# First layer of a four-layer graph kernel: two programs joined into one, scatters by half groups between gathers

**Profiler page.** The page is one execution under the profiler, slowest core; times in us unless marked ns, Lnnn a source line. Parts: engine busy times, 40 slices in busy tenths (PEclk is TensorE's granted clock), DMA queues, the critical chain, the costliest instruction groups (busy, mean ns, idle before and its releaser), DMA issues. The chain is left out here.

```text
span 4358.8 us, 50493 instructions
## 1 busy us (share of the span) xinstructions
PE 2700.6 (62%) x13582; PEld 1957.1 (45%) x13582; DVE 2757.7 (63%) x6187; ACT 1837.3 (42%) x3614; POOL 2827.0 (65%) x2477
## 2 busy tenths in 40 slices
PE   7894789799999995444599870038300025544692
PEld 4554689754444443333599750025200014444461
DVE  5458975433333336888788787789347982355891
ACT  4550000035555556989633136653125664322241
POOL 6734766635555556740377588777788877775376
PEclk9897998899999996555699985569755556565796
DMA  9994468743333336989899689984479972232351
GB/s 350 405 387 57 71 135 231 208 152 137 137 135 137 137 117 257 347 329 349 309 402 406 181 182 356 352 292 117 68 161 291 360 262 53 77 104 84 103 172 58
DMA packets 401335, 922.89 MB, mean 212 GB/s; under 512 B 88471, under 2 KB 171818, under 8 KB 401082
## 3 DMA queue, kind: packets, MB, share of 16 engines
q1 hardware_dynamic: 218114, 701.96, 43.7%
q0 software_dynamic: 155232, 164.95, 17.7%
q10 hardware_dynamic: 27736, 53.12, 3.3%
HBM read 547.43 MB, written 374.83 MB: 212 GB/s over the span
## 5 line engine op out<-in xcount | busy, mean ns | idle before, releaser
L1687 PE MATMUL conv_psum<-conv_room,l_rows 128*128 128x256 f32 (+3 forms) x784 | 239.9, 451 | 361.4 <-DVE conv_room L1726 324.1
L767 POOL DMA_INDIRECT h<-l_rows,l_oi x196 | 341.7, 1744 | 183.7 <-DMA h<-l_rows,l_oi 77.8
L1579 POOL DMA_INDIRECT l_rows<-x1n,far_end x196 | 219.9, 1122 | 272.7 <-POOLq L262 213.2
L1671 POOL DMA_INDIRECT u<-l_rows,sort_own x196 | 320.4, 1635 | 94.3 <-issue 54.9
L1231 ACT ACTIVATE mlp_act<-mlp_p_z,t,a 128x512 f32<-128x512 f32 x392 | 283.4, 773 | 230.3 <-PE mlp_p_z L1271 230.3
L1671 POOL DMA_INDIRECT x<-l_rows,sort_own x196 | 339.2, 1731 | 62.8 <-issue 61.3
L1271 PE MATMUL mlp_p_z<-mlp_hT,W1T 128*128 128x512 f32 x784 | 370.4, 595 | 1.6 <-DVE mlp_hT L1183 1.6
L1280 PE MATMUL mlp_p_z<-mlp_act,W2T 128*128 128x512 f32 x784 | 368.8, 593 | 0.0
L1510 PE MATMUL out_p_r<-ident,out_rb 128*128 128x128 f32 x784 | 192.8, 427 | 265.8 <-ACT out_rb L1489 265.8
L1196 DVE BATCH_NORM_STATS2 mlp_stats<-mlp_z 128x512 f32 (+1 forms) x196 | 135.7, 693 | 340.0 <-ACT mlp_z L1242 340.0
L1687 PEld LDWEIGHTS conv_psum<-conv_room,l_rows 128*128 128x128 f32 x784 | 144.9, 195 | 452.2 <-issue 365.6
(11 more groups left out here) (346 smaller groups left out, 7817.3 us busy)
## 6 DMA issues: line engine op xcount, KB each, us to landing
h<-prep_xb ACTq DMA_DIRECT2D x98, 512.0 KB, 7.5
l_arena<-h SPq DMA_DIRECT2D x98, 512.0 KB, 6.1
mlp_hb<-h SPq DMA_DIRECT2D x98, 512.0 KB, 3.6
z_t<-mlp_z POOLq DMA_DIRECT2D x98, 512.0 KB, 2.9
out_zb<-z_t SPq DMA_DIRECT2D x98, 512.0 KB, 6.6
x1n<-out_y SPq DMA_DIRECT2D x98, 512.0 KB, 5.5
base_qb<-x1n SPq DMA_DIRECT2D x98, 512.0 KB, 6.9
u<-base_ub SPq DMA_DIRECT2D x98, 512.0 KB, 5.7
```

The lines of the kernel that those rows point to most:

```text
L767: pool.indirect_dma_start(table, bass.IndirectOffsetOnAxis(ap=oi[:, e:e + 1], axis=0), rows[:, e, :], None, compute_op=ALU.add).then_inc(a ...
L1579: pool.indirect_dma_start(rows[:, e, :], None, table, bass.IndirectOffsetOnAxis(ap=g["far_end"][:, 1, e:e + 1], axis=0)).then_inc(arrived[ ...
L1671: pool.indirect_dma_start(self.table, at, self.rows[:, e, :], None, compute_op=ALU.add).then_inc(self.added[c], 16)
L1687: last = nc.tensor.matmul(self.p_T[s][:, n * P:self.SPAN], rows[:, w * self.CW + n, :], self.same[s][:, self.BLOCK[n]:self.BLOCK[n + 1]], ...
```

**Starting point.**

| what | value |
|---|---|
| median of three runs | 4363.7 us |
| the profiled execution, its own time | 4360.53 us |
| its span in the trace | 4358.8 us |
| mean granted TensorE clock over the span | 0.775 of full speed |
| first gather starts, last gather starts | 17.7 us, 272.8 us |
| a gather, from issue to landing, median (min, max) | 5.8 us (4.9, 7.0) |
| DMA share and rate, 100 to 300 us | 1.02 to 1.03, 403 to 412 GB/s |
| DMA share, 350 to 550 us | 0.26 to 0.45 |
| first scatter starts | 355.1 us |
| GpSimd busy in 450 to 500 us, 22 instructions | 36.18 us |
| PE busy of 50 us, from 50 to 300 us | 41.1 to 47.2 us |
| DVE busy of 50 us, from 350 to 600 us | 45.0 to 48.6 us |

**Reference program.**

```python
x = x + _L0(x), layernorm; then layers 1, 2 and 3 in the same way   # in short

def _L0(x, src, dst, edge_attr, We, be, W1, b1, g1, beta1, W2, b2, g2, beta2, eps):
    msg = relu(x[src] + edge_attr @ We.T + be)                  # 25000 x 128
    agg = segment_sum(msg, dst, num_segments=x.shape[0])
    h = (1.0 + eps) * x + agg                                   # 100000 x 128
    h = relu(_bn(h @ W1.T + b1, g1, beta1)) @ W2.T + b2         # _bn: moments over all nodes
    return relu(_bn(h, g2, beta2))
```

**Patch.** The two programs become one. GpSimd gathers the first 16 windows, then goes window by window: it scatters the first four columns of a window, gathers four columns of the window 15 ahead, scatters the last three columns, gathers three. After the twelve windows that have gathers between, only scatters are left. The rows are kept in a ring of 16 windows. Each half of a window is summed by itself, and waits for the half before it to land. The copy of `x` is issued within the first 56 groups instead of one chunk a group; a scatter also waits until the rows that it adds to are stored (`fill_need`). TensorE's and VectorE's work of both programs is interleaved by group; the sort pauses from group 56 to 98. The column sums are now a column of ones in the moments' matmul (`with_one`), and not VectorE's additions. `UNPACK` of the sorted lists is at chunk 60 instead of chunk 10. Names `raw`, `no_edge` and the rooms of SBUF and PSUM are rearranged to fit.

```diff
-def prepare(nc, g):
+def first_sum_and_norm(nc, g):
+    RING = g["L0_RING"]                  # 16 windows
+    EARLY = RING * WIN // 2              # 56
+    HALVES = ((0, 4), (4, WIN))
+    SORT_FIRST, SORT_PAUSE = 10, EARLY
+    UNPACK = 60
+    def sort_clock(t):
+        if SORT_FIRST <= t < SORT_PAUSE:
+            return t - SORT_FIRST
+        return t - GROUPS + SORT_PAUSE - SORT_FIRST if t >= GROUPS else -1
+    def fills(t):
+        return range(-(-CHUNKS * t // EARLY), -(-CHUNKS * (t + 1) // EARLY)) if t < EARLY else range(0)
         @block.sync
-            for m in range(CHUNKS):
...
-                sp.dma_start(xb[l][0:r, :], g["node_rows"](g["x"], m, r)).then_inc(x_in[l], 16)
+            for t in range(GROUPS):
+                for m in fills(t):
+                    load_x(m)
...
+                if t % WIN == 0 and t:
+                    load_keys(t // WIN * 2)
+                if t % WIN == 3:
+                    load_keys(t // WIN * 2 + 1)
-            sp.wait_ge(sums_ready, WINDOWS)
+            sp.wait_ge(need_ready, 1)
+            sp.wait_ge(ones_in, 1)
             for m in range(CHUNKS):
                 wait(sp, h_used, m - SLOTS + 1)
-                wait(sp, acc_ready, m - SLOTS + 1)
                 sp.wait_ge(added, sp.value_load(g["need"][0:1, m:m + 1], min_val=16 * WIN, max_val=16 * EC))
-                sp.dma_start(hb[l], hv[m, :, :]).then_inc(h_in[l], 16)
+                sp.dma_start(with_one[l][:, :, 0:D], hv[m, :, :].rearrange(...)).then_inc(h_in[l], 16)
         @block.gpsimd
-            for t in range(GROUPS):                       # in prepare
-                wait(pool, arrived[r], 32 * (t // WIN))
-                for c in two: pool.indirect_dma_start(rows[:, 2 * t + c, :], None, g["x"], ...)
-            for w in range(WINDOWS):                      # in first_sum_and_norm
-                pool.wait_ge(oi_ready, 2 * w + 2)
-                pool.wait_ge(sums_ready, w + 1)
-                wait(pool, added, 16 * WIN * w)
-                for e in range(w * WIN, (w + 1) * WIN):
-                    pool.indirect_dma_start(table, ..., rows[:, e, :], None, compute_op=ALU.add).then_inc(added, 16)
+            def gather(e):
+                t = e // 2
+                if e % 2 == 0:
+                    wait(pool, arrived[t % WIN], 32 * (t // WIN))
+                wait(pool, added, 16 * WIN * (e // WIN - RING + 1))
+                pool.indirect_dma_start(column(0, e), None, g["x"], ...).then_inc(arrived[t % WIN], 16)
+            def scatter(w, k):
+                c0, c1 = HALVES[k]
+                if k == 0:
+                    pool.wait_ge(oi_ready, 2 * w + 2)
+                    turns = pool.value_load(fill_need[0:1, w:w + 1], min_val=16, max_val=16 * (CHUNKS // SLOTS))
+                    for l in range(SLOTS):
+                        pool.wait_ge(stored[l], turns)
+                    nc.gpsimd.tensor_tensor(gate[:, w + 1:w + 2], gate[:, 0:1], gate[:, 0:1], ALU.add)
+                pool.wait_ge(sums_ready, 2 * w + k + 1)
+                wait(pool, added, 16 * (w * WIN + c0))
+                for c in range(c0, c1):
+                    e = w * WIN + c
+                    pool.indirect_dma_start(table, ..., column(w, c), None, compute_op=ALU.add).then_inc(added, 16)
+            for e in range(RING * WIN):
+                gather(e)
+            pool.wait_ge(need_ready, 1)
+            pool.wait_ge(zero_out, 48)
+            for w in range(WINDOWS):
+                for k in two:
+                    scatter(w, k)
+                    if 0 < w <= WINDOWS - RING:
+                        for c in range(*HALVES[k]):
+                            gather((w + RING - 1) * WIN + c)
         @block.tensor
+            for t in range(GROUPS + 2):
+                if t < GROUPS:
+                    message(t)
+                    if t + 1 < GROUPS:
+                        turn(t + 1)
+                    degrees(t)
+                    turn_sort(t)
+                if t % WIN == 5 and t < GROUPS:
+                    window_sums(t // WIN * 2)
+                if t % WIN == 1 and t >= WIN:
+                    window_sums(t // WIN * 2 - 1)
+            pe.wait_ge(deg_ready, 1)
             for m in range(CHUNKS):
+                turn_sort(GROUPS + m)
                 for j in range(J):
-                    last = nc.tensor.matmul(p_mom[:, 0:D], h, h, ...)
+                    last = nc.tensor.matmul(p_mom, with_one[l][0:r, j, 0:D], with_one[l][0:r, j, :], ...)
         @block.vector
+            for t in range(GROUPS):
+                ...                                       # hot_lo, hot_hi of two columns, as before
+                if t % WIN == 3:
+                    compare_keys(t // WIN * 2)
+                if t % WIN == 6:
+                    compare_keys(t // WIN * 2 + 1)
+                sort_on(t)
...
-                    add = nc.vector.tensor_tensor(acc[m % 2][0:r, :], acc[m % 2][0:r, :], hb[l][0:r, :], ALU.add)
```

More of the change, by code:

```diff
@@ L226, in first @@
                 return early.enter_context(nc.sbuf_tensor(name, shape, dt))
-            l0_rows = first("l0_rows", [P, EDGE_COLS, D])
+            L0_RING = 16
+            l0_rows = first("l0_rows", [P, L0_RING * WIN, D])
             WeT = first("WeT", [P, 2 * D])
@@ L275, in block @@
         return self.ctx.enter_context(self.nc.Block())
-def prepare(nc, g):
[L281 to L284, removed]
+def first_sum_and_norm(nc, g):
+    N, E, DE, NPAD = g["N"], g["E"], g["DE"], g["NPAD"]
+    EC, GROUPS, CHUNKS, NCOLS = g["EDGE_COLS"], g["GROUPS"], g["CHUNKS"], g["NCOLS"]
+    keys, ident, rows, table = g["keys"], g["ident"], g["l0_rows"], g["h_all"]
+    moments, W1T = g["moments"], g["W1T"]
     WINDOWS = EC // WIN
+    SLOTS = 7
+    assert CHUNKS % SLOTS == 0
     LAST_EDGES = E - (WINDOWS - 1) * SPAN
@@ L290, in prepare, with column, pair @@
     PARTS = 3
-    with Scope(nc, "prep") as sc:
+    HI = min(NCOLS, 512)
+    assert P <= NCOLS
+    RING = g["L0_RING"]
+    EARLY = RING * WIN // 2
+    HALVES = ((0, 4), (4, WIN))
+    HALF_SPAN = 4 * P
+    at_block = [[sum((c1 - c0 - k) * P for k in range(n)) for n in range(c1 - c0 + 1)] for c0, c1 in HALVES]
+    HALF_N = N // 2
+    FLIPS = 7
+    SORT_FIRST, SORT_PAUSE = 10, EARLY
+    LINE_STEPS = 21
+    SORT_PREP = 32
+    turn_at, back_at = [], []
+    sort_time = LINE_STEPS
+    for q in range(FLIPS):
+        turn_at.append(sort_time)
+        back_at.append(sort_time + 1 + (q + 2) // 2)
+        sort_time = back_at[q] + 1 + 4
+    DECODED = sort_time + 1
+    UNPACK = 60
[5 more added lines that the diff above has]
+        return range(-(-CHUNKS * t // EARLY), -(-CHUNKS * (t + 1) // EARLY)) if t < EARLY else range(0)
+    def column(w, c):
+        return rows[:, (w * WIN + c) % (RING * WIN), :]
+    def pair(t):
+        a = 2 * t % (RING * WIN)
+        return rows[:, a:a + 2, :].rearrange("p c f -> p (c f)")
+    with Scope(nc, "l0") as sc:
         two = range(2)
@@ new lines, in first_sum_and_norm @@
+        raw_zero, raw_in, sort_step, turned, turned_back, decoded, lists_out, lists_in = (
+            sc.sem(n) for n in ("raw_zero", "raw_in", "sort_step", "turned", "turned_back", "decoded", "lists_out",
+                                "lists_in"))
+        sort_ready, own_ready, packed, unpacked, eps_out = (
+            sc.sem(n) for n in ("sort_ready", "own_ready", "packed", "unpacked", "eps_out"))
+        key_in = [sc.sem(f"key_in{s}") for s in two]
+        h_in = [sc.sem(f"h_in{l}") for l in range(SLOTS)]
@@ L342, in prepare @@
+        ones_ready, added, ones_in = (sc.sem(n) for n in ("ones_ready", "added", "ones_in"))
+        same_ready, oi_ready, summed, sums_ready, h_used, dve_step, pe_step, std_ready = (
+            sc.sem(n) for n in ("same_ready", "oi_ready", "summed", "sums_ready", "h_used", "dve_step", "pe_step",
+                                "std_ready"))
         block = sc.block()
         NPARAM = 16
+        hv = g["chunked"](g["h_t"])
+        filled = [xb[:, l, 0:W] for l in range(SLOTS)]
+        with_one = [xb[:, l, :].rearrange("p (j f) -> p j f", f=D + 1) for l in range(SLOTS)]
@@ new lines, in first_sum_and_norm @@
+        buf_by_row, sorted_by_row, buf_by_col, sorted_by_col = [], [], [], []
+        buf, done = 0, SORT_PREP
+        for k in range(1, 9):
+            buf, done = (buf + 1 + k) % 2, done + 1 + 2 * k
+        for q in range(FLIPS + 1):
+            buf_by_row.append(buf)
+            sorted_by_row.append(done)
+            buf, done = (buf + 1 + q + 1) % 2, done + 1 + 2 * (q + 1)
+            buf_by_col.append(buf)
+            sorted_by_col.append(done)
+            buf, done = (buf + 1 + 8) % 2, done + 1 + 16
@@ L405, in _ @@
+            for t in range(GROUPS):
+                if t % WIN == 0 and t // WIN + 1 < EC // PART:
+                    load_attr(t // WIN + 1)
+                for m in fills(t):
+                    load_x(m)
+                if t == 0:
+                    load_params()
```

(197 more changed lines are left out.)

570 lines of the change are left out of this document (216 added, 354 removed).

**Estimate beforehand.** GpSimd's indirect transfers bound it: first gathers end at 164 us; scatters 402, gathers 110 and waits 108 give 784, plus 12 and a 26 us tail about 822 instead of 892, 70 us earlier: 4294 us, range 4235 to 4345.

**Effect.** The kernel now needs 0.53% less time.

| | before | after |
|---|---|---|
| median of seven runs | 4363.61 us (4360.13 to 4365.49) | 4337.58 us (4330.43 to 4351.58) |
| ratio | | 0.9947, 95% interval 0.9933 to 0.9961 |
| the profiled execution, its own time | 4360.53 us | 4336.34 us |
| its span | 4358.8 us | 4334.6 us |
| mean granted TensorE clock | 0.775 | 0.768 |

A forecast was written before the change was run, and what follows sets the result against it.

The forecast's parts named there:

- GpSimd's chain of gathers and scatters sets the end: Where the change acts, GpSimd's indirect transfers set the end; the next stage begins at about 822 us instead of 892.
- its idle time before the first scatter (273 to 355 us) and before late sums goes away: On GpSimd, the change removes the nearly idle 273 to 355 us and the 39.1 us lost to late sums.
- the tail from the last scatter's end to the next stage: After the scatters, a tail of 26 us until the next stage begins at about 822 us.
- the later stages: Stages after the scatters' tail, claimed to stay as they are.
- The sum: 84 gathers 110 us, 196 scatters 402 us.: Along GpSimd after 164 us: 196 scatters at 1.75 plus 0.31 us make 402 us, 84 gathers 110 us.
- I add 12 us because the first scatters meet the full copy.: At GpSimd's first scatters, 12 us added to the 784 us sum for meeting the full copy.
- About 32 waits with nothing to hide behind, at 3.4 us, 108 us.: GpSimd's half boundaries: of 55 waits some 24 hide behind gathers; about 32 exposed at 3.4 us make 108 us.
- TensorE follows GpSimd.: TensorE's sums shrink from 199.5 to about 114 us; it is through by 450 to 500 us, as the last gather lands.
- The moments: TensorE's work after its sums: some 175 us more, before the last scatter.
- The other side: 6.6 us at every one of the 55 boundaries, 363 us.: Every half boundary costs the longest recorded wait, gathers or not: 363 us instead of 108, kernel about 4540 us.

**Why the prediction was right in its way and wrong in its size.**

The main cause of the measured outcome: the scatters started 187.5 us earlier, and 112 us of that went to the 84 gathers that now stand between them and 69 us to longer and more numerous waits of GpSimd for scatters to land (110 to 179 us), so that the last scatter, and with it the kernel, came 26 us earlier. GpSimd now waits at 55 boundaries, in the middle and at the end of each window, where the scatters of one half must have landed before those of the next half go out. These waits are 54.5 us beside the copy of x, where leaving out the copy's loads, half of its bytes, brought them to 15.3 us and the kernel from 4337.6 to 4304 us. They are 124 us in the last fifteen windows, which have no gathers between the halves; taking away the middle wait of these windows alone (with the sums of three columns of each left out of h) brought the kernel to 4279 us.

- *GpSimd's chain of gathers and scatters sets the end, and its idle time before the first scatter (273 to 355 us) and before late sums goes away.* Right. The first scatter came at 167.6 us for 164 forecast, the wait for late sums fell from 39.1 to 9.4 us, the tail from the last scatter's end to the next stage was 28 us for 26, and the later stages did not move.
- *The sum: 84 gathers 110 us, 196 scatters 402 us.* Nearly right, 112 and 380 us, issue included. The scatters were 22 us cheaper than counted.
- *"I add 12 us because the first scatters meet the full copy."* This step failed most. The forecast had about 19 us for the ten boundaries beside the copy: these 12 us, and 3.4 us for each of the two without gathers. They took 54.5 us, 36 more. Eight of the ten were taken as hidden behind three or four gathers. Such boundaries are hidden after 330 us, where the same pattern at 90 GB/s waited 0.2 us in all; at 390 GB/s the gathers, 4 to 5 us, were not enough and 3.5 to 6 us were left. With half the copy's bytes (about 270 GB/s) the ten waits were 15.3 us.
- *About 32 waits with nothing to hide behind, at 3.4 us, 108 us.* The price was too low. The 29 from 520 us on took 124 us above the issue time, where 3.4 us each makes 99 and the forecast's 30 make 102. The 3.4 us was a mean of two kinds, about 2.5 us with quiet DMA engines and 5 to 6.6 us beside loads of h. The halves put the middle wait of each window just after the release of the chunk loads: 5.8 us there, 2.5 us at the window's end. With all loads held back until the last scatter, 26 of the 29 were 2.3 to 2.6 us, and all of them 69 us.
- *TensorE follows GpSimd.* Right. Its sums went from 199.5 to 112.5 us. The moments, the products over `h` that follow, were forecast from about 500 us and began at 543.7 us; TensorE still waited for loads of `h`, which wait for scatters, and not the other way round.
- *The other side: 6.6 us at every one of the 55 boundaries, 363 us.* It did not come: 16 boundaries were hidden altogether, and all waits were 179 us.

In sum: 796 us were forecast for the last scatter's end and 839.6 measured. The start gave 4 us, the waits 59, and scatters and gathers took back 19 to 20.

What stays open: without the middle wait in the last fifteen windows the kernel was 58 us faster than the changed one, and no run shows how much of that a full version would keep, with 28 products a window instead of 16 and real rows instead of spare ones; and whether a copy that really leaves the DMA engines free in the early windows helps in total, since spreading it over 98 groups left their share at 0.99 from 160 to 330 us and the time at 4335 us. The split of a window cost no waits where gathers stood between the halves and the DMA engines were busy 0.44 of the time, from 330 to 520 us; in the other two stretches it did. Unsplit windows with gathers between them were not tried.

**What to carry to other kernels.**

Price a wait for a DMA to land by what else is on the DMA engines at that moment, not by its mean over a stage: here it was 2.5 us in quiet, about 5.8 us beside loads, and beside a full copy 9.2 us, or 3.5 to 6 us on top of three or four gathers. Splitting a batch of dependent scatters doubles the landings that are waited for; here it was free only where other work filled the gap, so elsewhere try whole batches first. Work that is moved out of the shadow of a saturated copy onto the longest chain is no longer free: 84 gathers cost 112 us there.

**What the runs showed of the hardware.**

- Eight times as many packets for the loads of h (98 chunks, 512 bytes instead of 4 KB) moved the same bytes with a landing of 6.9 instead of 6.1 us (median), and no time that could be told: 4337.58 against 4335.77 us. The Trainium skill (DMA: Bandwidth & Descriptors, "Specifications") names 512 bytes as the smallest transfer at line rate; the traces agree in that packets of 512 bytes cost little.
- A scatter's issue takes GpSimd 1.553 us on average from 700 us on in the changed kernel, where VectorE is nearly idle, and 1.733 us in the kernel before, where VectorE adds chunks of 128 x 1024 for 22 to 33 of every 50 us from 700 to 850 us. From 700 us on in the kernel before, the 11 scatters that no VectorE instruction overlaps took 1.54 to 1.55 us each, and the other 54 took 1.77 us on average. Two neighbours from its timeline:

```profile
773.95 1.54 POOL L767 DMA_INDIRECT h<-l_rows,l_oi  x1 [0.30 <-issue]
775.80 2.54 POOL L767 DMA_INDIRECT h<-l_rows,l_oi  x1 [0.30 <-issue]
```

  An addition of 1.23 us starts on VectorE at 775.70 us, just before the second. Over 196 scatters the issue became 21 us shorter. That VectorE is the reason was not tried by a run of its own. The Trainium skill (SBUF — State Buffer, "SBUF: two separate sides") says that a VectorE instruction with two SBUF inputs and a GpSimd instruction that reads SBUF can block each other at a shared port. The additions have two such inputs and the scatters' index lists lie in SBUF, so the rows fit that, and no run here isolates it.
- 392 KB stored in packets of 32 bytes kept the DMA engines full for about 9 us, and the wait for scatters to land in that stretch was 6.5 us, without any load of h on the engines. No run takes that store away.
